# Cross attention on one core: the stores of one slot of eight move to GpSimd's queue, in three DMAs each

## The chip, the cores and the metric

One core of a Trainium2 chip runs the whole kernel. The metric is the time of the program on the chip, in microseconds (us), as the median of several runs. The profile is of one execution of the same program.

## What is computed

There are 64 independent batches of cross attention. `x` is (64, 512, 512), `ctx_1024` is (64, 77, 512), both in fp32:

```python
scores = einsum('brd,bfd->brf', x, ctx)      # 512 x 77 for each batch
weights = softmax(scores, axis=-1)
context = einsum('brf,bfd->brd', weights, ctx)
return x + context
```

## The kernel before

The host lays each batch out transposed: 128 lines (one for each partition), each with the 512 rows of x times 4 chunks of 128 features, and behind them the 77 keys. A batch is loaded in one DMA of 128 lines of 9472 B (1184 KB) and stored in one DMA of 128 lines of 8192 B (1024 KB). There are `UNROLL = 8` slots for loads (`xc_sb`) and 8 for results (`out_sb`); batch b uses slot b % 8.

A pipeline goes over the batches, written out for each engine in `step(i, t)`, with a loop over rounds of eight steps between peeled ends:

- SP (SyncE) issues all loads. `reload` (line 177) waits until all four chunks of batch b - 8 are added (`chunk_added`), which frees the slot, and issues the load of batch b. The first eight loads are issued at the start. SP also stores the last two batches by chunk (line 172).
- TensorE: `score` (L267) of batch t, `turn_ctx` (L277) and `turn_probs` (L287), which transpose keys and weights, and `attend` (L300) of batch t - 2.
- VectorE: `find_max` (L416), which runs once for each batch right after its scores, `low_ctx` and `low_probs` (L396), `invert_sum` (L424) and `add` (L391), which adds x to the context of batch t - 2 in four chunks and writes `out_sb`. `add` waits, for a slot used before, until the earlier store out of it has landed (`stored[slot]`).
- ScalarE: `exponentiate` (L358), copies out of PSUM (L323), and at the end of step t the store of batch t - 2 (`store`, L348), which waits for that batch's four chunks.
- GpSimd: in step t it waits for the load of batch t + 1, then `normalise` (L224) of batch t into `probs`, then `arrange_ctx` (L209, L210) of batch t + 1. It issues no DMA.

A DMA is spread over the core's 16 DMA engines. Its semaphore (`x_loaded`, `stored`) gets 16 increments, one after each engine's share, and every wait is for all of them. SP's DMAs are queue q1 in the profile, ScalarE's are q10.

Of the kernel before, what the change touches and what calls it, by code (L numbers as in the profile page):

```python
# [41 lines left out]
P = 128  # L42
UNROLL = 8
Q = 32
H = 64
DMA = 16
# [2 lines left out]
TILES = 4  # L49
CHUNKS = 4  # L50
LINE = 64

class Batch:
# [10 lines left out]

def cross_attention(nc, xcT, outT):
    B, _, W = xcT.shape
    K, T, C = KEYS, TILES, CHUNKS
    R = T * P
# [5 lines left out]
    PEEL = (B - 1) % UNROLL  # L75
# [3 lines left out]
    with ExitStack() as stack:  # L79
        def sbuf(name, shape, dtype=F32):  # L80
            return stack.enter_context(nc.sbuf_tensor(name, shape, dtype))
# [4 lines left out]
        def semaphore(name):  # L86
            return stack.enter_context(nc.semaphore(name))
# [6 lines left out]
        out_sb = [sbuf(f"out_sb{s}", [P, C * R]) for s in range(UNROLL)]  # L94
# [21 lines left out]
        stored = [semaphore(f"stored{s}") for s in range(UNROLL)]  # L116
# [20 lines left out]
        context_ready = semaphore("context_ready")  # L137
        chunk_added = semaphore("chunk_added")

        def tiles(bank):  # L140
            return bank[:, 0:T * K].rearrange("p (t k) -> p t k", t=T)

# [12 lines left out]
        @block.sync  # L155
        def _(sp):
            def load(b):
                if b.offset > 0:
                    sp.dma_start(xc_sb[b.slot][:], xcT[b.index]).then_inc(x_loaded[b.slot], DMA)
                    return  # L160

                sp.dma_start(xc_sb[0][:, T * R:W], xcT[0, :, T * R:W]).then_inc(first_ctx_loaded, DMA)
                for t in range(T):
                    rows = slice(t * R, t * R + R)
                    sp.dma_start(xc_sb[0][:, rows], xcT[0, :, rows]).then_inc(first_loaded[t] if t else x_loaded[0], DMA)

            def store_by_chunk(b):

                for c in range(C):
                    sp.wait_ge(chunk_added, b.index * C + c + 1)  # L170
                    part = slice(c * R, c * R + R)
                    sp.dma_start(outT[b.index, :, part], out_sb[b.slot][:, part]).then_inc(stored[b.slot], DMA)

            def reload(i, t):
                b = Batch(i, t)

                sp.wait_ge(chunk_added, (b.index - UNROLL) * C + C)
                load(b)

            for t in range(UNROLL):  # L180
                load(Batch(0, t))

            rounds = B // UNROLL - 1
            with sp.Fori(0, rounds) as i:
                for u in range(UNROLL):
                    reload(i, UNROLL + u)
            for t in range(UNROLL + rounds * UNROLL, B):
                reload(0, t)

            for t in range(B - 2, B):  # L190
                store_by_chunk(Batch(0, t))

            for s in range(UNROLL):
                by_chunk = s in ((B - 2) % UNROLL, (B - 1) % UNROLL)
                stores = len(range(s, B, UNROLL)) + (C - 1 if by_chunk else 0)
                sp.wait_ge(stored[s], stores * DMA)

        @block.gpsimd
        def _(pool):
            nc.gpsimd.memset(identity[:], 0.0).then_inc(identity_zeroed, 1)  # L200

            pool.wait_ge(identity_zeroed, 1)
            nc.gpsimd.affine_select(out=identity[:], in_=identity[:], compare_op=ALU.not_equal, fill=1.0,
                                    base=0, pattern=[[-1, P]], channel_multiplier=1).then_inc(identity_ready, 1)

            def arrange_ctx(b):

                cols, source = ctx_cols[b.parity], ctxT_sb[b.slot]
                nc.gpsimd.tensor_copy(cols[:, :, 0:K], source[:])  # L209
                nc.gpsimd.tensor_copy(cols[:, :, K:K + Z], source[:, :, Q:K]).then_inc(ctx_cols_ready, 1)  # L210

            def wait_for_sums(b):
                if b.offset >= 2:

                    pool.wait_ge(probs_turned, b.index - 1)

                pool.wait_ge(inv_sum_ready, b.index + 1)

            def normalise(b):

                scale = inv_sum[b.parity][:].unsqueeze(2)
                for cols, keys in ((slice(0, K), slice(0, K)), (slice(K, K + Z), slice(Q, K))):
                    source = exps[b.parity][:, :, keys]
                    last = nc.gpsimd.tensor_tensor(probs[b.parity][:, :, cols], source,  # L224
                                                   scale.to_broadcast(list(source.shape)), ALU.mult)
                last.then_inc(probs_ready, 1)

            def step(i, t):

                b = Batch(i, t + 1)  # L230
                pool.wait_ge(x_loaded[b.slot], b.round * DMA + DMA)
                if t >= 1:
                    pool.wait_ge(ctx_turned, b.index - 1)
                wait_for_sums(Batch(i, t))
                normalise(Batch(i, t))
                arrange_ctx(b)

            pool.wait_ge(first_ctx_loaded, DMA)
            arrange_ctx(Batch(0, 0))
            steps(pool, step, end=B - 1)  # L240
            wait_for_sums(Batch(0, B - 1))
            normalise(Batch(0, B - 1))
# [76 lines left out]
        @block.scalar  # L319
        def _(act):  # L320
            def copy(out, in_):

                return nc.scalar.activation(out, in_, ACT.Copy)  # L323

            def high_ctx(b):
                stack0, stack1 = ctx[b.parity]
                act.wait_ge(ctx_turned, b.index + 1)
                if b.offset >= 2:

                    act.wait_ge(context_ready, b.index * C - C)  # L330
                copy(stack0[:], ctx_ps[:])
                copy(stack1[3 * Q:P, :], ctx_ps[0:Q, :]).then_inc(ctx_high_ready, 1)

            def high_probs(b):
                stack0, stack1 = pT[b.parity]
                act.wait_ge(probs_turned, b.index + 1)
                copy(stack1[0:3 * Q, :], pT_ps[0:3 * Q, :])

            def complete_probs(b):
                stack0, stack1 = pT[b.parity]  # L340

                copy(stack1[3 * Q:P, :], pT_ps[0:Q, :])
                copy(stack0[2 * Q:P, :], pT_ps[2 * Q:P, :]).then_inc(probs_high_ready, 1)

            def store(b):

                act.wait_ge(chunk_added, b.index * C + C)
                act.dma_start(outT[b.index], out_sb[b.slot][:]).then_inc(stored[b.slot], DMA)  # L348

            def exponentiate(b):  # L350

                act.wait_ge(neg_max_ready, b.index + 1)
                if b.offset >= 2:

                    act.wait_ge(probs_ready, b.index - 1)
                s = b.parity
                for r in range(T):
                    last = nc.scalar.activation(exps[s][:, r, :], tiles(scores[s])[:, r, :], ACT.Exp,  # L358
                                                bias=neg_max[s][:, r:r + 1], accum_out=row_sum[s][:, r:r + 1])
                last.then_inc(exps_ready, 1)  # L360

            def step(i, t):
                if t >= 1:
                    high_probs(Batch(i, t - 1))
                exponentiate(Batch(i, t))
                if t >= 1:
                    complete_probs(Batch(i, t - 1))
                high_ctx(Batch(i, t))
                if t >= 2:
                    store(Batch(i, t - 2))  # L370

            steps(act, step, end=B)
            high_probs(Batch(0, B - 1))
            complete_probs(Batch(0, B - 1))

        @block.vector
        def _(dve):
# [6 lines left out]
            def add(b, c):  # L384

                dve.wait_ge(context_ready, b.index * C + c + 1)
                if b.offset >= UNROLL and c == 0:

                    dve.wait_ge(stored[b.slot], b.round * DMA)
                out = out_sb[b.slot][:, c * R:c * R + R].rearrange("p (t r) -> p t r", t=T)  # L390
                nc.vector.tensor_tensor(out, context[c][:].rearrange("p (t r) -> p t r", t=T),  # L391
                                        x_sb[b.slot][:, :, c, :], ALU.add).then_inc(chunk_added, 1)
# [52 lines left out]
            for c in range(2):  # L445
                add(Batch(0, B - 2), c)
# [34 lines left out]
```

## Time and profile before

| | us |
|---|---|
| median of 3 runs | 360.59 |
| lowest and highest run | 360.23, 360.66 |
| the profiled execution | 360.58 |
| its span, from first to last instruction | 358.7 |

The busy times are shares of the span. TensorE's spans overlap and their ends are modelled, so a high share doesn't say by itself that TensorE is the bound. TensorE's granted clock is 0.996 of full speed over the whole span. The transfers' share counts the core's 16 DMA engines. In the page's slices each digit is a tenth, and a slice is 9.0 us. Start times in the timeline are from the start of the span.

### The profile page before, as it was taken

To read this page: it belongs to the slowest core of one execution; us is meant where nothing else is said; L and a number is where in the kernel's file an instruction comes from. 1 tells how busy PE (TensorE), PEld (TensorE's weight loads), DVE (VectorE), ACT (ScalarE), POOL (GpSimd) and SP (SyncE) were. 2 spreads that over 40 slices of the span, in tenths; PEclk is the share of its full clock that TensorE was granted. 3 is DMA by queue.
4 is the path that set the end of the run, shared out by engine and by line. 5 is a ranking of instruction groups with operands and counts; after the bars stand their busy time and mean duration, and the time that the engine had idled before them with its cause. 6 is when DMAs were issued, how large, how long until landed. Compare 5 with 4: busy or idle time off the path is not lost.

```text
span 358.7 us, 13808 instructions
## 1 busy us (share of the span) xinstructions
PE 340.2 (95%) x5132; PEld 294.3 (82%) x5132; DVE 277.4 (77%) x519; ACT 268.1 (75%) x833; POOL 116.9 (33%) x262
## 2 busy tenths in 40 slices
PE   8899999999999999999999999999999999999972
PEld 6788888888888888888888888887888878878851
DVE  1387888878888888888888888778777787787883
ACT  1787787778778877877787788777687787776860
POOL 1432443344234324433442343242332433423310
PEclk9999999999999999999999999999999999999998
DMA  7999999999999999999999999999999999998466
GB/s 249 430 412 426 422 427 422 423 424 425 429 427 425 427 426 425 426 432 426 427 425 425 428 429 426 425 426 428 426 429 425 427 427 424 428 430 348 164 274 214
DMA packets 19888, 144.93 MB, mean 404 GB/s; under 512 B 2208, under 2 KB 2336, under 8 KB 3872
## 3 DMA queue, kind: packets, MB, share of 16 engines
q1 hardware_dynamic: 10944, 79.70, 53.4%
q10 hardware_dynamic: 8928, 65.02, 43.1%
q8 instruction: 10, 0.16, 0.2%
q14 instruction: 6, 0.05, 0.0%
HBM read 77.59 MB, written 67.11 MB: 403 GB/s over the span
## 4 chain that ended last, share of the span: by engine, by line
PE 60%; DMA 30%; DVE 3%; ACT 3%; issue 2%; POOL 0%; DVEq 0%; ACTq 0%; SPq 0%; POOLq 0%
DMA xc_sb<-xcT 30%; PE scores L267 27%; PE context L300 19%; PE pT_ps L287 7%; PE ctx_ps L277 5%; DVE out_sb L391 2%; ACT exps L358 2%; PE context L249 2%; ACT pT L323 1%; DVE pT L396 0%; POOL probs L224 0%; DVE ctx L396 0%; DVEq L79 0%; ACTq L79 0%; DVE inv_sum L424 0%
## 5 line engine op out<-in xcount | busy, mean ns | idle before, releaser
L323 ACT ACTIVATE pT<-pT_ps 96x512 fp32r<-96x512 f32 (+2 forms) x192 | 113.5, 591 | 69.5 <-PE pT_ps L287 67.2
L391 DVE TENSOR_TENSOR out_sb<-context,xc_sb 128x512 f32<-128x512 f32 x256 | 164.3, 684 | 0.5
L267 PE MATMUL scores<-xc_sb 128*64 128x77 f32 x4096 | 152.6, 231 | 6.5 <-DMA xc_sb<-xcT 6.5
L267 PEld LDWEIGHTS scores<-xc_sb 128*64 128x64 f32 x4096 | 142.6, 136 | 19.3 <-DMA xc_sb<-xcT 11.9
L224 POOL TENSOR_TENSOR probs<-exps,inv_sum 128x308 f32<-128x308 f32 (+1 forms) x128 | 73.6, 598 | 226.3 <-DVE inv_sum L424 144.5
L300 PE MATMUL context<-pT,ctx 128*128 128x512 f32 x512 | 134.2, 404 | 0.8 <-issue 0.8
L300 PEld LDWEIGHTS context<-pT,ctx 128*128 128x128 f32 x512 | 91.4, 189 | 17.9 <-issue 1.2
L358 ACT ACTIVATE exps<-scores,neg_max 128x77 f32<-128x77 f32 x256 | 78.3, 317 | 8.1 <-DVE neg_max L416 8.1
L416 DVE TENSOR_REDUCE neg_max<-scores 128x4 f32<-128x308 f32 x64 | 30.6, 479 | 64.8 <-PE scores L267 64.8
L323 ACT ACTIVATE ctx<-ctx_ps 128x512 fp32r<-128x512 f32 (+1 forms) x128 | 75.7, 591 | 2.3
L358 ACT ACTIVATION_READ_ACCUMULATOR exps<-scores,neg_max 128x1 f32 x256 | 51.1, 200 | 0.0
L396 DVE TENSOR_TENSOR pT<-pT_ps,pT 77x512 fp32r<-77x512 f32 x64 | 43.3, 677 | 1.1 <-ACT pT L323 1.0
L287 PE MATMUL pT_ps<-identity,probs 128*128 128x128 f32 x256 | 41.9, 286 | 2.2 <-DVE pT L396 2.1
L396 DVE TENSOR_TENSOR ctx<-ctx_ps,ctx 77x512 fp32r<-77x512 f32 x64 | 43.3, 677 | 0.7 <-ACT ctx L323 0.6
L277 PEld LDWEIGHTS ctx_ps<-identity,ctx_cols 128*128 128x128 f32 x256 | 31.7, 140 | 9.2 <-POOL ctx_cols L210 0.8
L277 PE MATMUL ctx_ps<-identity,ctx_cols 128*128 128x128 f32 x256 | 38.6, 273 | 0.5 <-DVE ctx L396 0.5
L287 PEld LDWEIGHTS pT_ps<-identity,probs 128*128 128x128 f32 x256 | 26.7, 140 | 8.0 <-POOL probs L224 2.7
L209 POOL COPY ctx_cols<-xc_sb 128x308 f32<-128x308 f32 x64 | 28.6, 448 | 1.6 <-DMA xc_sb<-xcT 1.6
L210 POOL COPY ctx_cols<-xc_sb 128x180 f32<-128x180 f32 x64 | 21.9, 342 | 0.0
L424 DVE RECIPROCAL inv_sum<-row_sum 128x4 f32<-128x4 f32 x64 | 11.4, 178 | 7.2 <-ACT exps L358 2.9
L249 PE MATMUL context<-ones 128*128 128x512 f32 x12 | 5.5, 642 | 1.5 <-DVE ones L379 1.5
L249 PEld LDWEIGHTS context<-ones 128*128 128x128 f32 x12 | 3.8, 327 | 2.4 <-DVE ones L379 1.5
(11 smaller groups left out, 3.9 us busy)
## 6 DMA issues: line engine op xcount, KB each, us to landing
xc_sb<-xcT SPq DMA_DIRECT2D x63, 1184.0 KB, 21.4
outT<-out_sb ACTq DMA_DIRECT2D x62, 1024.0 KB, 18.5
outT<-out_sb SPq DMA_DIRECT2D x8, 256.0 KB, 3.0
xc_sb<-xcT SPq DMA_DIRECT2D x4, 256.0 KB, 4.2
xc_sb<-xcT SPq DMA_DIRECT2D x1, 160.0 KB, 2.3
```

The costliest lines, as they stand in the source:

```text
L209: nc.gpsimd.tensor_copy(cols[:, :, 0:K], source[:])
L210: nc.gpsimd.tensor_copy(cols[:, :, K:K + Z], source[:, :, Q:K]).then_inc(ctx_cols_ready, 1)
L224: last = nc.gpsimd.tensor_tensor(probs[b.parity][:, :, cols], source, scale.to_broadcast(list(source.shape)), ALU.mult)
L267: last = nc.tensor.matmul(tiles(scores[b.parity])[h, t, :], x_sb[b.slot][:, t, c, h], ctxT_sb[b.slot][:, c, :], start=(c == 0), stop=(c == ...
L277: last = nc.tensor.transpose(ctx_ps[:, c * P:(c + 1) * P], ctx_cols[b.parity][:, c, :], identity[:])
L287: last = nc.tensor.transpose(pT_ps[:, t * P:(t + 1) * P], probs[b.parity][:, t, :], identity[:])
L300: last = nc.tensor.matmul(context[c][:], ctx[b.parity][n][:, c * P:(c + 1) * P], pT[b.parity][n][:], start=(n == 0), stop=(n == 1))
L323: return nc.scalar.activation(out, in_, ACT.Copy)
L358: last = nc.scalar.activation(exps[s][:, r, :], tiles(scores[s])[:, r, :], ACT.Exp, bias=neg_max[s][:, r:r + 1], accum_out=row_sum[s][:, r ...
L391: nc.vector.tensor_tensor(out, context[c][:].rearrange("p (t r) -> p t r", t=T), x_sb[b.slot][:, :, c, :], ALU.add).then_inc(chunk_added, 1)
L396: return nc.vector.tensor_tensor(out, value, high.bitcast(F32), ALU.subtract)
L416: nc.vector.tensor_reduce(neg_max[b.parity][:], tiles(scores[b.parity]), AX.X, ALU.max, negate=True).then_inc(neg_max_ready, 1)
```

## The change

The batches of slot 3 (3, 11, 19, ... 59, eight of 64) are no longer stored by ScalarE in one DMA but by GpSimd in three: lines 0 to 125 in full, then lines 126 and 127 with the first half of their columns, then the same two lines with the second half. GpSimd issues them at the end of its step t, for batch t - 3, after `arrange_ctx`, and waits first for the batch's four chunks. All three count on the slot's semaphore, so `stores_of` gives three stores for each batch of slot 3 where `add` and the end of SP's program wait for it. `FIRST_PARTS` and `PARTS` hold the same two halves; they differ in name only. The loads, the computation and the other stores stay as they are.

```diff
--- before.py
+++ after.py
@@ -49,6 +49,9 @@
 TILES = 4
 CHUNKS = 4
 LINE = 64
+BY_POOL = 3
+MANY = 126
+HALVES = 2
 
 
 class Batch:
@@ -137,6 +140,14 @@
         context_ready = semaphore("context_ready")
         chunk_added = semaphore("chunk_added")
 
+
+        assert B % UNROLL == 0 and BY_POOL + 3 < PEEL and BY_POOL < UNROLL - 2
+        FIRST_PARTS = (slice(0, 2 * R), slice(2 * R, C * R))
+        PARTS = (slice(0, 2 * R), slice(2 * R, C * R))
+
+        def stores_of(slot, rounds):
+            return rounds * (len(PARTS) + 1) + len(FIRST_PARTS) - len(PARTS) if slot == BY_POOL else rounds
+
         def tiles(bank):
             return bank[:, 0:T * K].rearrange("p (t k) -> p t k", t=T)
 
@@ -192,7 +203,7 @@
 
             for s in range(UNROLL):
                 by_chunk = s in ((B - 2) % UNROLL, (B - 1) % UNROLL)
-                stores = len(range(s, B, UNROLL)) + (C - 1 if by_chunk else 0)
+                stores = stores_of(s, len(range(s, B, UNROLL))) + (C - 1 if by_chunk else 0)
                 sp.wait_ge(stored[s], stores * DMA)
 
         @block.gpsimd
@@ -225,6 +236,15 @@
                                                    scale.to_broadcast(list(source.shape)), ALU.mult)
                 last.then_inc(probs_ready, 1)
 
+            def store(b):
+
+                pool.wait_ge(chunk_added, b.index * C + C)
+                parts = FIRST_PARTS if b.offset == BY_POOL else PARTS
+                for lines, cols in [(slice(0, MANY), slice(0, C * R))] + [(slice(MANY, P), part) for part in parts]:
+                    half = (cols.stop - cols.start) * 4 // HALVES
+                    nc.gpsimd.dma_start(outT[b.index, lines, cols], out_sb[b.slot][lines, cols],
+                                        max_dma_last_dim=half).then_inc(stored[b.slot], DMA)
+
             def step(i, t):
 
                 b = Batch(i, t + 1)
@@ -234,6 +254,8 @@
                 wait_for_sums(Batch(i, t))
                 normalise(Batch(i, t))
                 arrange_ctx(b)
+                if t % UNROLL == BY_POOL + 3:
+                    store(Batch(i, t - 3))
 
             pool.wait_ge(first_ctx_loaded, DMA)
             arrange_ctx(Batch(0, 0))
@@ -366,7 +388,7 @@
                 if t >= 1:
                     complete_probs(Batch(i, t - 1))
                 high_ctx(Batch(i, t))
-                if t >= 2:
+                if t >= 2 and t % UNROLL != BY_POOL + 2:
                     store(Batch(i, t - 2))
 
             steps(act, step, end=B)
@@ -386,7 +408,7 @@
                 dve.wait_ge(context_ready, b.index * C + c + 1)
                 if b.offset >= UNROLL and c == 0:
 
-                    dve.wait_ge(stored[b.slot], b.round * DMA)
+                    dve.wait_ge(stored[b.slot], stores_of(b.slot, b.round) * DMA)
                 out = out_sb[b.slot][:, c * R:c * R + R].rearrange("p (t r) -> p t r", t=T)
                 nc.vector.tensor_tensor(out, context[c][:].rearrange("p (t r) -> p t r", t=T),
                                         x_sb[b.slot][:, :, c, :], ALU.add).then_inc(chunk_added, 1)
```

## Rows read from the trace of the kernel before

**Rows 1.** The page: busy time, GB/s in 40 slices, the two data queues.

```profile
PE 340.2 (95%) x5132; PEld 294.3 (82%) x5132; DVE 277.4 (77%) x519; ACT 268.1 (75%) x833; POOL 116.9 (33%) x262
...
GB/s 249 430 412 426 422 427 422 423 424 425 429 427 425 427 426 425 426 432 426 427 425 425 428 429 426 425 426 428 426 429 425 427 427 424 428 430 348 164 274 214
...
q1 hardware_dynamic: 10944, 79.70, 53.4%
q10 hardware_dynamic: 8928, 65.02, 43.1%
```

**Rows 2.** Timeline, the row maximum of four batches: start, duration, instruction.

```profile
220.17 0.48 DVE L416 TENSOR_REDUCE neg_max<-scores 128x4 f32<-128x308 f32 x1 [0.79 <-PE scores L267]
...
225.37 0.48 DVE L416 TENSOR_REDUCE neg_max<-scores 128x4 f32<-128x308 f32 x1 [0.79 <-PE scores L267]
...
230.89 0.48 DVE L416 TENSOR_REDUCE neg_max<-scores 128x4 f32<-128x308 f32 x1 [1.13 <-PE scores L267]
...
341.76 0.48 DVE L416 TENSOR_REDUCE neg_max<-scores 128x4 f32<-128x308 f32 x1 [1.13 <-PE scores L267]
```

**Rows 3.** Waits from 215 to 320 us: total, times, longest.

```profile
POOL probs L224 <- DMA xc_sb<-xcT: 66.9, 18, 3.9
```

**Rows 4.** Two stages: five engines' busy time, then clock, transfers' share, GB/s.

```profile
0.00:20.00 20.00, 17.05 (x230) 14.07 (x231) 6.58 (x17) 9.63 (x33) 5.05 (x16) 1.00 0.91 348
...
277.50:319.80 42.30, 40.03 (x632) 34.66 (x631) 32.54 (x62) 31.73 (x97) 14.52 (x32) 1.00 1.01 427
```

**Rows 5.** DMA issues from 30 to 62, 102 to 144, 271 to 313 us.

```profile
xc_sb<-xcT SPq DMA_DIRECT2D x6, 1184.0 KB, 15.5
outT<-out_sb ACTq DMA_DIRECT2D x6, 1024.0 KB, 11.0
...
xc_sb<-xcT SPq DMA_DIRECT2D x8, 1184.0 KB, 19.4
...
xc_sb<-xcT SPq DMA_DIRECT2D x8, 1184.0 KB, 26.8
outT<-out_sb ACTq DMA_DIRECT2D x8, 1024.0 KB, 23.4
```

**Rows 6.** Transfers from 327 to 340 us, in 40 slices, and the loads' queue.

```profile
GB/s 411 382 303 306 202 80 76 54 54 403 432 454 483 378 403 432 252 29 25 25 29 25 29 25 29 29 403 407 378 454 382 454 432 303 29 25 25 25 25 25
...
q1 hardware_dynamic: 23, 0.18, 3.4%
```

**Rows 7.** The chain that ended last, its last load.

```profile
312.48 26.81 DMA xc_sb<-xcT
```

**Rows 8.** ScalarE's store issues, and the time to landing of the second.

```profile
312.46 0.37 ACTq L348 DMA_DIRECT2D outT<-out_sb  x1
...
317.99 0.34 ACTq L348 DMA_DIRECT2D outT<-out_sb  x1
...
334.65 0.34 ACTq L348 DMA_DIRECT2D outT<-out_sb  x1
...
340.19 0.34 ACTq L348 DMA_DIRECT2D outT<-out_sb  x1
...
DMA to landing us min/median/max: 22.3/22.3/22.3
```

**Rows 9.** Timeline of GpSimd and TensorE in one batch, and of batch 63.

```profile
202.73 0.49 POOL L224 TENSOR_TENSOR probs<-exps,inv_sum 128x180 f32<-128x180 f32 x1
...
204.48 0.65 PE L287 MATMUL pT_ps<-identity,probs 128*128 128x128 f32 x4
...
207.27 1.15 POOL L224 TENSOR_TENSOR probs<-exps,inv_sum 128x308 f32<-128x308 f32 x2 [3.38 <-DVE inv_sum L424]
...
340.92 0.34 POOL L210 COPY ctx_cols<-xc_sb 128x180 f32<-128x180 f32 x1
...
344.50 1.15 POOL L224 TENSOR_TENSOR probs<-exps,inv_sum 128x308 f32<-128x308 f32 x2 [3.25 <-DVE inv_sum L424]
...
346.27 0.63 PE L287 MATMUL pT_ps<-identity,probs 128*128 128x128 f32 x4 [1.67 <-DVE pT L396]
```

## The prediction

> **What bounds the kernel now.** I read the page first, then the pace of the batches, then the queues, and last the end of the loads.
>
> The page shows TensorE at 95% and the transfers at 412 to 432 GB/s from the second slice to the 36th, mostly 427, with 53.4 + 43.1 = 96.5% of the 16 engines' time in the two data queues [rows 1]. Either could be the bound, so I took the pace. VectorE's row maximum runs once a batch: it starts 5.20 us apart up to 225.37 us, then 5.52 us later, and from 230.89 to 341.76 us, over 20 batches, every 5.54 us [rows 2]. Two regimes, then: 42 batches at the compute's own pace, and 21 steps that are longer, 0.32 + 20 x 0.344 = 7.2 us in all. From 223 us on the releaser of `probs` is the load `xc_sb<-xcT`, 18 times up to 320 us [rows 3]; a batch before, it was VectorE's `inv_sum`, as in [rows 9].
>
> Why 5.54? A batch moves 1184 + 1024 KB, 2.261 MB. At 427 GB/s that is 5.29 us, 0.25 us less than the pace at which the last parts of the loads arrive. The transfers' rate is 427 GB/s in both regimes [rows 1, 4], so the mean engine needs 5.29 us a batch, and something that every load has to wait for needs 5.54. The time from a load's issue to its landing grows from 15.5 to 26.8 us and then stands still, because from there on the loads themselves hold back the next issues [rows 5]. The stretch from 327 to 340 us says what it is: after most of the load traffic is over, the rate lies at 25 to 29 GB/s for long stretches, one sixteenth of 427, and the loads' queue still holds 3.4% of 16 engines' time, about half of one engine, with packets of stores beside it [rows 6]. One engine of the sixteen is behind, by about 5% of its work (5.54 / 5.29), and it works off loads and stores in turn while fifteen stand idle. The chain agrees: the last load is under way from 312.48 to 339.29 us [rows 7], and the last 19.4 us to the end of the span are the last batches' compute and stores.
>
> So the time is: when the slow engine has done its share of load 63, plus 19.4 us. What else it does before that moment counts; what TensorE, VectorE, ScalarE and GpSimd do in the middle doesn't, as long as they stay within the 0.34 us a batch or before batch 42.
>
> **The price of a store on the slow engine.** It does eight lines of a load and eight of a store in 5.54 us, 0.693 us a pair; by bytes (8192 to 9472) a store line is 0.32 us, a store of eight lines 2.57 us. The store issued at 317.99 us (batch 56; 340.19 is 60) lands 22.3 us later, at 340.3 [rows 8]. So when load 63 lands, 64 loads and 56 stores have been done: after the eight loads at the start, one for one, with four stores still queued. Those four are done in the tail, where the transfers have room. That is worth something, and it comes from the stores' queue being as long as the loads'.
>
> **The change, part by part.**
>
> *ScalarE loses eight issues.* Each takes 0.34 us [rows 8]; ScalarE is not the bound, and would only wait for TensorE longer. 0.
>
> *GpSimd gains eight waits and 24 issues*, on a third queue. The wait on `chunk_added` is for a batch whose chunks were added a step earlier, so nothing is queued behind it. Each store is issued after `arrange_ctx` in step t, about 341.3 us for batch 59 against 334.65 us now: 6.6 us later [rows 8, 9]. The reload of the slot waits for the adds and not for the store, and the adds of eight batches later come about 33 us after the new issue, against 22.3 us to land: 0. What GpSimd needs to issue three DMAs no row shows. Lower bound: 3 x 0.34 us as on ScalarE. In the middle GpSimd is idle for 3.38 us before `probs`, and TensorE's transposes start at 204.48, 1.26 us after `probs` has ended (202.73 + 0.49) [rows 9]: 4.6 us are covered, and what goes beyond delays a compute that has 7.2 us to give away. Only the last one (batch 59, beside the last normalise) can reach the end directly. There the cover is 3.25 us of idle time plus the 0.62 us between the end of `probs` (345.65) and the start of the transpose (346.27) that waits for it [rows 9], 3.9 us. An issue of 2 us each would cost 2.1 us. I take 0, and keep +2.1 for the range. The adds are VectorE's and the loads' issues SP's: neither moves.
>
> *One store in eight leaves the queue of the other stores.* This is the term that I think decides. Served one for one, the slow engine gives the loads half its packets only while the other half has something to give; today that half is made of stores in ScalarE's queue. After the change ScalarE's queue gets 7 stores for 8 loads, and the third queue is served beside both. By load 63 the moved stores 3, 11, ... 51 are done, seven of them. To serve 56 beside them, one for each load after the eighth, ScalarE's queue would need 56, and of the batches up to 59 it is given only 52. So it runs empty, and the count of stores before load 63 lies between 56 (everything served in order of issue, cost 0) and 52 + 7 = 59 (nothing left queued, 3 x 2.57 = 7.7 us). Its queue loses a store in each round of 42 us against the loads and has four to lose, so it is empty before the seventh; but each time it is empty the loads catch up a little. I take two stores: **+5.1 us**.
>
> *The shape: 126 lines, then 2 lines twice.* The cap on the last dimension cuts every line of 8192 B in two (and the 4096 B pieces in two). What smaller packets cost a byte is bounded below by nothing (packets of 8192 and 9472 B run at 427 GB/s together) and above by the first 20 us, with 2048 B packets and the start in them, at 348 GB/s [rows 4]: 23% on seven stores of 2.57 us, 4.1 us. That stretch has the start's idle time in it, so I take 0. What matters is which engine gets which lines. 128 lines fall on 16 engines as eight each (8928 packets of ScalarE's queue are 62 x (128 + 16) [rows 1]); 126 don't divide by 16 (14 engines with nine lines each would be even), and no row of before shows such a transfer. Bounds: the slow engine gets nine lines each time (126 / 14), one more than now, 7 x 0.32 = +2.2 us; or none, 7 x 2.57 = -18 us, of which only the stall of 7.2 us and the term above can be had. Between: if the light engines are others each time, it gets its sixteenth on average, 0. I take this, as the total of bytes a round is the same and nothing in the rows ties the slow engine to the first or last lines.
>
> On this the Trainium skill (DMA: Bandwidth & Descriptors, Why a DMA increments its semaphore by 16 and not by 1) states a rule: a DMA uses the largest number of engines up to 16 that divides the outer dimension, and one from GpSimd takes so many consecutive engines from a cursor that goes round. By it 126 lines go to 14 engines, nine lines each, and the pieces to two engines each; 14 + 2 + 2 = 18, so each store starts two engines further on, and eight stores go once round the sixteen. The light pair would be another each time, and the sum would again be 0 for the shape. No row here shows the cursor.
>
> **Sum.** 360.6 (the profiled execution; span 358.7, 1.9 us outside it; the runs' median is 360.59, the same) + 5.1 + 0 + 0 = **365.7 us**. The likeliest case's own range is 361.5 (a third of a store queued less) to 370.5 (7.7 + 2.2); the bounds of the packets' and of GpSimd's price lie beyond it and I count them with the last rival.
>
> **Rivals.**
>
> *The slow engine is spared each time (22%), faster.* If the two engines that the 126 lines leave out are the same ones at every store, and the slow one is among them, it does up to 2.57 us less a store. Per round it is behind by 8 x 0.25 = 2.0 us against the mean, so this alone would close it. The stall disappears: 360.6 - 7.2 = 353.4 us, TensorE's pace to the end. It turns the sign from 5.1 / 7 = 0.73 us saved a store, a little over two lines of eight, and ends the stall from 12.3 / 7 = 1.76 us. For: 64 KB of 1104 KB a round is 5.8%, close to the 5% missing. Against: the three DMAs would have to bring any rotation back to its start each time. By another rule on the same page (same section) GpSimd's DMAs sometimes go over all 16 engines with the remainder on the last: 126 lines would be eight on fifteen and six on the last, 2 lines less, 7 x 0.64 = 4.5 us back, and if that is the slow one the time is 361.2; that is inside the next case.
>
> *No effect (15%).* The queues are served as if in order of issue, or a relief of about two lines pays for the queue effect: 360.6 us, within 0.7. For: the bytes are the same and the transfers stay full. Against: loads land 26.8 us after issue and stores after 23.4 us [rows 5], though a slot's store and its next load are issued at one moment (312.46 and 312.48) [rows 7, 8]; served in order they would land together, so the queues are served separately. The Trainium skill (same page, Rules for kernel authors) holds that spreading DMAs over issuing engines gives no bandwidth; here the rate would stay 427 GB/s, and this rival's time would be 360.6.
>
> *GpSimd is too slow at issuing (7%).* Beyond the 4.6 us covered, eight stores share the time by which the loads are late, 7.2 + 5.1 = 12.3 us, 1.5 us each: it decides from 6.1 us for three DMAs. At 2.3 us each it is 0.8 us over, eight times: 365.7 + 6 = 372 us; at 3 us each 389 us.
>
> **Chances.** Likeliest 56%, spared 22%, no effect 15%, GpSimd 7%. The measurement can tell 0.2%, 0.7 us, from no change. Faster: 22% and a small part of the middle cases, 24%. Same: 15%. Slower: 61%. The range goes from 353.0 (it takes in the spared case) to 369.5; left out are the last rival, the top of the likeliest and some of the spared case.
>
> **What would show it.** A third queue with eight stores of packets of 4 KB and less; 54 issues of ScalarE and 24 of GpSimd. The queue effect: loads' time to landing higher than 19.4 us at 102 to 144 us, ScalarE's stores' lower towards the end, and the first batch that waits for a load well before 223 us (some 30th to 40th). If instead no batch waits and the maxima stay 5.19 us apart to the end, the slow engine is spared. If the pace is again 5.54 us from about 223 us on, nothing happened. The shape: with a rotation the loads' times to landing sink once, after one of the stores, and don't stay down. GpSimd: idle time before `probs` of less than 3.4 us once in eight, and PE waiting for `probs`. I am wrong if the slow engine's loads are not what ends last, or if a queue's empty turns are worth less than I think.

## The result and the profile after

The changed kernel is slower: 363.38 us as the median of 4 runs (363.04 to 363.63) against 360.41 us of before beside it (359.61 to 360.66), a ratio of 1.0081 with a 95% interval of 1.0067 to 1.0094. The forecast was 365.7 us, so the loss is 3.0 us where 5.1 was expected. The profiled execution took 363.04 us with a span of 361.3 us, against 360.58 and 358.7 us. One kernel further down, the one without the cap, was in a slower state in four of its six runs, its profile among them, and its ratio is of the other two.

The page after: the engines' busy times, GB/s in 40 slices of 9.0 us, the three data queues, and the DMA issues (count, KB each, median us to landing).

```profile
PE 340.3 (94%) x5132; PEld 294.1 (81%) x5132; DVE 277.5 (77%) x519; ACT 267.7 (74%) x833; POOL 131.8 (36%) x286
...
GB/s 256 424 408 424 426 422 420 425 422 423 423 427 427 426 425 427 424 429 425 426 425 429 424 421 410 411 426 426 426 414 423 421 422 353 346 416 390 169 264 324
...
q1 hardware_dynamic: 10944, 79.70, 53.2%
q10 hardware_dynamic: 7776, 56.63, 37.5%
q0 software_dynamic: 2944, 8.39, 6.4%
...
xc_sb<-xcT SPq DMA_DIRECT2D x63, 1184.0 KB, 24.6
outT<-out_sb ACTq DMA_DIRECT2D x54, 1024.0 KB, 13.1
outT<-out_sb POOLq DMA_DIRECT2D x8, 1008.0 KB, 18.4
...
outT<-out_sb POOLq DMA_DIRECT2D x16, 8.0 KB, 19.4
```

The compute is what it was: PE is busy for 340.3 us against 340.2 in [rows 1]. ScalarE's queue lost 5.6 points, the third queue q0 takes 6.4. The loads' median time to landing is 24.6 us over the whole run, against 21.4 before, and that of ScalarE's stores is 13.1 us, against 18.5 before. All data packets of q0 in the trace are of 4096 B, those of the two small DMAs too; none of 2048 B is there.

The timeline after, the row maximum of some batches (one a batch; start and duration).

```profile
147.40 0.48 DVE L438 TENSOR_REDUCE neg_max<-scores 128x4 f32<-128x308 f32 x1 [0.80 <-PE scores L289]
153.06 0.48 DVE L438 TENSOR_REDUCE neg_max<-scores 128x4 f32<-128x308 f32 x1 [1.26 <-PE scores L289]
158.59 0.48 DVE L438 TENSOR_REDUCE neg_max<-scores 128x4 f32<-128x308 f32 x1 [1.14 <-PE scores L289]
...
214.04 0.48 DVE L438 TENSOR_REDUCE neg_max<-scores 128x4 f32<-128x308 f32 x1 [0.89 <-PE scores L289]
219.15 0.48 DVE L438 TENSOR_REDUCE neg_max<-scores 128x4 f32<-128x308 f32 x1 [0.80 <-PE scores L289]
...
268.13 0.48 DVE L438 TENSOR_REDUCE neg_max<-scores 128x4 f32<-128x308 f32 x1 [1.90 <-PE scores L289]
275.12 0.48 DVE L438 TENSOR_REDUCE neg_max<-scores 128x4 f32<-128x308 f32 x1 [2.59 <-PE scores L289]
...
346.42 0.48 DVE L438 TENSOR_REDUCE neg_max<-scores 128x4 f32<-128x308 f32 x1 [1.14 <-PE scores L289]
```

The first late load is that of batch 28: the step that ends at 153.06 us is 5.66 us long, the next 5.53, where before the first such step ended at 230.89 us [rows 2]. Then something comes that before didn't have: about 214 to 224 us the steps are 5.1 to 5.2 us again, and about 268 to 275 us they are 6.3 and 7.0 us. The last maximum starts at 346.42 us, 4.66 us later than before.

The DMA issues after, of 102 to 144 us, and the waits of GpSimd in the whole run (total, times, longest).

```profile
xc_sb<-xcT SPq DMA_DIRECT2D x8, 1184.0 KB, 24.9
outT<-out_sb ACTq DMA_DIRECT2D x7, 1024.0 KB, 14.1
outT<-out_sb POOLq DMA_DIRECT2D x1, 1008.0 KB, 18.4
```

```profile
POOL probs L235 <- DVE inv_sum L446: 110.5, 36, 7.8
POOL probs L235 <- DMA xc_sb<-xcT: 105.5, 28, 5.2
```

From 102 to 144 us the loads took 24.9 us where they took 19.4 before [rows 5], and ScalarE's stores 14.1 us where they took 15.9. `probs` waited for a load 28 times.

The chain that ended last, after: its last load and its last instruction.

```profile
317.70 26.25 DMA xc_sb<-xcT
...
357.09 0.60 DVE out_sb L413
```

Load 63 landed at 317.70 + 26.25 = 343.95 us against 339.29 us [rows 7]: **4.66 us later, where 5.1 were forecast**. But the span ends 17.35 us after that, and not 19.4. The missing 2.0 us are in the wait for the last stores. Here are SP's waits for stores and the GB/s of the tail, before (339 to 359 us, 0.5 us a slice) and after (341 to 362 us, 0.525 us a slice):

```profile
SPq L196 <- DMA outT<-out_sb: 4.7, 2, 2.4
```

```profile
SPq L207 <- DMA outT<-out_sb: 2.5, 1, 2.5
```

```profile
GB/s 33 16 33 49 459 360 410 393 393 49 82 33 33 16 197 360 508 311 475 299 373 307 352 82 381 369 373 299 365 377 381 393 176 33 29 25 25 16 0 0
```

```profile
GB/s 36 16 34 18 31 31 16 47 94 374 468 343 390 273 289 297 304 328 320 359 430 390 429 406 410 359 363 316 402 386 386 394 375 375 379 300 66 0 0 0
```

Before, the last slices read 33, 29, 25, 25, 16: for 2.5 us one engine alone is at work, at 1/16 of 427 GB/s, and SP waits for stores twice, 4.7 us in all. After, the rate falls from 300 to 66 to 0, all engines end together, and SP waits once, 2.5 us. The 17.35 us can be seen only in a kernel like this one, where the slow engine isn't what ends last; whole stores, below, give 17.3 us again (361.7 - 344.42). So the kernel before had two ends that were nearly level: load 63 plus 17.35 us (339.29 + 17.35 = 356.6), and the slow engine's whole work (358.7). The change moved the first to 361.3 us, past the second: 361.3 - 358.7 = 2.6 us, the 4.66 less 2.0 of distance.

The trace also has the time of each of the 16 increments of a load's semaphore, and so shows the late engine by itself. For load 63 the fifteenth increment came at 328.50 us before and the sixteenth at 339.29; in the change at 332.45 and 343.95. One engine is 10.8 us behind all others, and 11.5 us in the change. From load to load that last increment comes 5.54 us later before. In the change it comes after 2.9 and 3.5 us for loads 40 and 41, and after 2.8 and 3.9 us for loads 56 and 57: ScalarE's queue had nothing left on that engine and the loads had nearly all of its turns. This is the catching up that the timeline shows from 214 us on.

GpSimd's own part, from the timeline after:

```profile
213.36 1.94 POOL L245 DMA_DIRECT2D outT<-out_sb  x3
216.64 1.14 POOL L235 TENSOR_TENSOR probs<-exps,inv_sum 128x308 f32<-128x308 f32 x2 [1.34 <-DVE inv_sum L446]
```

Three DMAs are issued in 1.94 us, and GpSimd still waits 1.34 us for `inv_sum` before the next `probs`, where it waited 3.38 us [rows 9]. In the tail (345.86 to 347.80 us) it is the same: 1.38 us are left before 349.17 us.

### The profile page after: what moved, and what is told of

It is laid out like the page before. It is cut to its first block, busy times and chain, and to the rows that moved or that the text cites. A ratio compares the mean times of both kernels' runs of the same rounds, so it can differ in the third digit from the quotient of the medians.

```text
span 361.3 us, 13854 instructions
## 1 busy us (share of the span) xinstructions
PE 340.3 (94%) x5132; PEld 294.1 (81%) x5132; DVE 277.5 (77%) x519; ACT 267.7 (74%) x833; POOL 131.8 (36%) x286
## 3 DMA queue, kind: packets, MB, share of 16 engines
q0 software_dynamic: 2944, 8.39, 6.4%
## 4 chain that ended last, share of the span: by engine, by line
PE 50%; DMA 40%; DVE 3%; ACT 3%; issue 2%; SPq 1%; DVEq 0%; ACTq 0%
DMA xc_sb<-xcT 40%; PE scores L289 24%; PE context L322 16%; PE pT_ps L309 6%; PE ctx_ps L299 4%; DVE out_sb L413 2%; ACT exps L380 2%; ACT pT L345 1%; SPq L176 0%; DVE pT L418 0%; DVE ctx L418 0%; DVEq L82 0%; ACTq L82 0%; DVE inv_sum L446 0%; SPq L173 0%
## 5 line engine op out<-in xcount | busy, mean ns | idle before, releaser
L245 POOL DMA_DIRECT2D outT<-out_sb x24 | 15.6, 653 | 0.0
## 6 DMA issues: line engine op xcount, KB each, us to landing
xc_sb<-xcT SPq DMA_DIRECT2D x63, 1184.0 KB, 24.6
outT<-out_sb ACTq DMA_DIRECT2D x54, 1024.0 KB, 13.1
outT<-out_sb POOLq DMA_DIRECT2D x16, 8.0 KB, 19.4
```

## The experiments

Each ratio is to the kernel before on the same chip. The landings and rates of a trace are set beside the one trace of before, which is from another run and for most kernels from another chip. In the diffs only the lines that matter are shown. "Engine 14 and 15" and the like count engines from the place where GpSimd's first DMA is taken to begin.

**Whole stores from GpSimd: the queue without the shape.**

```diff
-                for lines, cols in [(slice(0, MANY), slice(0, C * R))] + [(slice(MANY, P), part) for part in parts]:
-                    half = (cols.stop - cols.start) * 4 // HALVES
-                    nc.gpsimd.dma_start(outT[b.index, lines, cols], out_sb[b.slot][lines, cols],
-                                        max_dma_last_dim=half).then_inc(stored[b.slot], DMA)
+                nc.gpsimd.dma_start(outT[b.index], out_sb[b.slot][:]).then_inc(stored[b.slot], DMA)
```

> GpSimd stores the batches of slot 3 in one DMA of 128 lines with no cap, so the shape is that of before and only the queue is new. Theory (the third queue takes turns away from the loads on the slow engine): nearly all of the loss stays, 362.5 to 365 us, load 63 lands 3 to 5 us later than before, and batches wait for loads from about batch 28 on. Rival (the shape, smaller packets or the nine lines, costs the time): 360.4 us, within 0.7, and the waits begin at batch 42 again.

363.37 us, ratio 1.0085 [1.0064, 1.0106], against 363.38 us of the change. The third queue alone gives the whole loss, and the shape of the three DMAs adds nothing to the total. The last load of its chain:

```profile
318.23 26.19 DMA xc_sb<-xcT
```

It lands at 344.42 us, 5.1 us later than before. The waits begin at another place (168.68 us is the first long step, batch 31 rather than 28) but end alike.

What a store in the third queue does can be read on the late engine. The last increment of a load comes 5.5 us after that of the load before, and once for each of GpSimd's stores seen there (batches 19, 27, 35 and 51) 8.29, 8.07, 8.32 and 8.21 us after it; batch 43's is spread over two loads. That is 2.5 to 2.8 us more for eight lines, where the prediction had 2.57. While all three queues have something, the loads get one turn in three and not one in two.

**Four slots of eight.** GpSimd stores the batches of slots 0 to 3 whole.

```diff
-                if t % UNROLL == BY_POOL + 3:
+                if 3 <= t % UNROLL <= BY_POOL + 3:
-                if t >= 2 and t % UNROLL != BY_POOL + 2:
+                if t >= 2 and not 2 <= t % UNROLL <= BY_POOL + 2:
```

> GpSimd stores the batches of slots 0 to 3 whole, in one DMA each, four times as many as with slot 3 alone (363.4 us). Theory (loads lose turns only until all stores issued so far are done, three stores more before load 63 at most): load 63 lands no more than 7.7 us later than before (339.3 us), up to 347 us, and the end up to 366 us, less than twice the loss of one slot. Rival (each store that GpSimd issues costs its own 0.4 us): four times the loss, 372 us.

363.44 us, ratio 1.0081 [1.0062, 1.0099]: four times the stores, the same loss. There is a ceiling, as the theory has it, and the price doesn't add up store by store. The issues of the page of this kernel:

```profile
xc_sb<-xcT SPq DMA_DIRECT2D x63, 1184.0 KB, 22.6
outT<-out_sb POOLq DMA_DIRECT2D x32, 1024.0 KB, 11.0
outT<-out_sb ACTq DMA_DIRECT2D x30, 1024.0 KB, 13.4
```

Load 63, issued at 317.57 us, lands 25.6 us later, at 343.2 us, 3.9 us later than before and well inside the 7.7. At the end of this kernel the loads are no longer late: the last maximum is at 346.89 us, near the change's 346.42, because of the batches that waited earlier.

**Later issue, old queue.** ScalarE issues the stores of slot 3 one step later. They come right behind those of slot 4; the expectation wrongly says ahead of them.

```diff
-                if t >= 2:
+                if t >= 2 and t % UNROLL != 5:
                     store(Batch(i, t - 2))
+                if t % UNROLL == 6:
+                    store(Batch(i, t - 3))
```

> Before, with ScalarE issuing the stores of slot 3 one step later, right ahead of those of slot 4, in its own queue. Only the later issue is tried. Theory: the queue of the slow engine is still full of stores, so nothing changes: 360.4 us within 0.7. Rival (the later issue of these stores is what moves the time): 362 us or more.

360.28 us, ratio 0.9988 [0.9976, 1.0000]: no loss for a delay of one step, 5.5 us; GpSimd's is 6.6 us. So a later issue by itself is not the cause. The time is as expected, but not the way to it. The issue of load 63 and its time to landing, then GB/s of 336 to 359 us (0.575 us a slice):

```profile
309.40 0.33 SPq L159 DMA_DIRECT2D xc_sb<-xcT  x1
...
DMA to landing us min/median/max: 26.8/26.8/26.8
```

```profile
GB/s 28 28 43 285 385 413 442 427 385 413 370 442 86 57 456 456 413 413 281 328 378 111 378 371 335 363 356 374 395 143 29 25 25 25 25 25 25 29 0 0
```

Load 63 lands at 336.2 us, 3.1 us earlier than before, and yet the span is 358.7 us again, with one engine alone for the last 4.6 us (29, 25, ... 29). Part of the 3.1 us was there early: load 31 landed at 158.75 us against 161.61. Here 55 stores had landed before load 63, one less than before.

**One queue for loads and stores.** SP issues each store right after the load into the same slot.

```diff
                 load(b)
+                store(Batch(i, t - UNROLL))
```

> Before, with all stores issued by SP, each right after the load into the same slot, so loads and stores are served in order of issue by one queue. Theory (what counts is how many stores the slow engine does before load 63): 55 of them instead of 56, so load 63 lands some 2.6 us earlier, near 336.7 us, and waits for loads begin later than batch 42; the tail is longer by about as much, since the slow engine has one store more to do in it: 358.5 to 361 us. Rival (the order of loads and stores on the slow engine doesn't matter): load 63 lands at 339.3 us within 0.5.

360.88 us, ratio 1.0000 [0.9983, 1.0017]. The last load of the chain, and GB/s of 336 to 360 us (0.6 us a slice):

```profile
308.22 28.12 DMA xc_sb<-xcT
```

```profile
GB/s 27 27 41 410 410 410 423 55 55 68 27 27 314 423 369 423 331 386 348 89 379 365 341 345 355 393 362 102 27 20 27 24 27 24 27 24 27 24 7 0
```

Load 63 lands at 308.22 + 28.12 = 336.3 us; 336.7 were worked out from one store less ahead of it. With the other kernels, and over different chips, the landing of load 63 follows the stores that landed before it: 55 of them and 336.2 or 336.3 us (later issue, one queue), 56 and 339.3 us (before), 57 and 343.2 us (four slots), 58 and 344.0 or 344.4 us (the change, whole stores). The time doesn't follow, since the slow engine is alone for the last 6.6 us. That is the other side of the change: the fewer stores ahead of load 63, the longer that engine works at the end. Its total is the floor: 358.7 us before and with the later issue, 359.8 us here.

**Fixed light engines, in phases.** `PARTS` becomes one piece, `(slice(0, C * R),)`, and `FIRST_PARTS` one, two, five or eight pieces, so that the cursor that the prediction takes into account comes back after each store and the light pair is fixed.

```diff
-        PARTS = (slice(0, 2 * R), slice(2 * R, C * R))
+        PARTS = (slice(0, C * R),)
```

> The last two lines go in one DMA, not in two halves, so a store takes 14 + 2 = 16 turns of GpSimd's cursor and the two light engines should be the same ones at each store. Theory (a cursor goes round, one fixed engine is slow): if the light pair holds the slow engine the waits for loads vanish and the time is 352 to 356 us; if it doesn't, the slow engine gets nine lines at each store and the time is 365 to 369 us. Rival (engines are not chosen by a cursor, or which engine is slow changes): as the change, 363.4 us within 0.7.

> The first store in two halves, all later ones in one DMA of the two lines: the light pair is fixed from the second store on, and two engines further on than with one part throughout. Theory: of this kernel and the one with one part throughout at most one can be fast (352 to 356 us); the other, or both, are slower than the change, 365 to 369 us. Rival (no cursor): both alike, 363.4 us.

> The first store's last two lines in five pieces, all later ones in one DMA: the light pair is fixed, ten engines further on than with one part throughout and eight further than the shifted kernel. Those two were both slower than the change (366.1 and 366.9 us). Theory (one fixed engine is slow, the cursor goes round): six pairs are left, and if this one holds the slow engine the waits for loads vanish and the time is 352 to 356 us; otherwise 365 to 368 us again. Rival (a store by GpSimd costs what it costs, whichever engines are light): 365 to 368 us for any pair.

> As the one-part kernel, with the first store's two lines in eight pieces, so that engines 12 and 13 (counted as before) are the light pair from the second store on. They are the only ones of the sixteen that no kernel so far has spared. Theory (one fixed slow engine, a cursor that goes round): it must be one of these two; it gets one line of eight at each of seven stores, some 15 us less work than with nine lines, the waits for loads vanish and the time is 352 to 356 us. Rival (stores of this form cost some 3 us more than whole ones, whichever engines they spare): 366 to 368 us, as for the other three pairs; then the order of the engines, or their being fixed, is not what I take it for.

The times: 366.12, 366.91, 367.35 and 366.56 us, ratios 1.0166 [1.0140, 1.0192], 1.0190 [1.0160, 1.0221], 1.0205 [1.0175, 1.0234] and 1.0173 [1.0146, 1.0199]. All four are some 3 us slower than the change. None is fast. (Five pieces are 14 + 10 = 24 turns, so that pair lies eight engines from the one-part kernel's and six from the shifted one's; the expectation has ten and eight.)

The traces show why. Here is the row maximum while the store of batch 27 is served, in the change and then in the kernel with one part:

```profile
175.29 0.48 DVE L438 TENSOR_REDUCE neg_max<-scores 128x4 f32<-128x308 f32 x1 [1.19 <-PE scores L289]
180.85 0.48 DVE L438 TENSOR_REDUCE neg_max<-scores 128x4 f32<-128x308 f32 x1 [1.17 <-PE scores L289]
186.41 0.48 DVE L438 TENSOR_REDUCE neg_max<-scores 128x4 f32<-128x308 f32 x1 [1.16 <-PE scores L289]
192.13 0.48 DVE L438 TENSOR_REDUCE neg_max<-scores 128x4 f32<-128x308 f32 x1 [1.34 <-PE scores L289]
```

```profile
175.91 0.48 DVE L438 TENSOR_REDUCE neg_max<-scores 128x4 f32<-128x308 f32 x1 [1.04 <-PE scores L289]
182.54 0.48 DVE L438 TENSOR_REDUCE neg_max<-scores 128x4 f32<-128x308 f32 x1 [2.23 <-PE scores L289]
189.51 0.48 DVE L438 TENSOR_REDUCE neg_max<-scores 128x4 f32<-128x308 f32 x1 [2.57 <-PE scores L289]
195.34 0.48 DVE L438 TENSOR_REDUCE neg_max<-scores 128x4 f32<-128x308 f32 x1 [1.43 <-PE scores L289]
```

The steps are 5.56, 5.56 and 5.72 us in the change, and 6.63, 6.97 and 5.83 us with one part. The increments say the same of the late engine. In the change four of the five stores that can be seen there (batches 19, 35, 43, 51) hold its loads up by 3.0 to 3.4 us each, which fits nine lines beside the 2.5 to 2.8 us of eight, and batch 27's by 0.2 us: at that store the late engine was nearly spared. In the four one-part kernels all five stores hold it up (by 2.7 to 3.6 us in the first of them), so it was in the light pair at none of them. One spared store is worth some 3 us, of the 2.7 to 4.0 us between them and the change.

**Four light engines.** From the second store on 108, 4 and 16 lines, which gives four engines two lines and twelve engines ten.

```diff
+                    pieces = [(slice(0, 108), whole, 4096), (slice(108, 112), whole, 4096), (slice(112, P), whole, 4096)]
```

> Three light pairs were tried and none held the slow engine (366.1, 366.9, 367.4 us). Here, from the second store on, GpSimd sends 108 lines (nine each on 12 engines), 4 lines (one each on the other four) and 16 lines (one each on all): four engines get two lines of eight, the others ten, and 12 + 4 turns bring the cursor back. The first store's pieces set the phase so that, counting from the light pair of the one-part kernel as engines 14 and 15, engines 2 to 5 are light. Theory (one fixed slow engine): if it is among these four, seven stores give back six lines of 0.32 us each, 13 us, and the waits for loads vanish: 352 to 356 us. If it isn't, it gets two lines more than in whole stores, +4.5 us: 366 to 370 us. Rival (the extra cost of such stores is in their form, whichever engine is slow): 366 to 370 us in every phase.

> The same with engines 8 to 11 light. 352 to 356 us if the slow engine is among them, otherwise 366 to 370 us. At most one of the two phases can be fast if one engine is slow.

369.07 and 368.67 us, ratios 1.0233 [1.0211, 1.0256] and 1.0216 [1.0189, 1.0243]. Over whole stores that is 5.5 us on average for two lines more at each of seven stores, and it was 2.8 to 4.0 us for one line more: 0.4 to 0.6 us a line against the 0.32 us that I had. The increments bear out two lines more: every store holds the late engine's loads up by 3.3 to 3.7 us. So the cost goes with the lines that fall on the late engine. With the pairs above, all sixteen engines as I count them should have been spared once, and the late one never was. That another engine became as late as the one spared is ruled out: in each of these six kernels a single engine is 11 to 14 us behind the other fifteen at load 63. Either the slow engine isn't the same one on every chip (the six ran on four chips), or the order or the start of the cursor isn't what I take it for. This stays open.

**In turn.** Both the 126 and the 2 lines in halves, alternately: 14 + 2 + 14 + 2 turns.

```diff
-                for lines, cols in [(slice(0, MANY), slice(0, C * R))] + [(slice(MANY, P), part) for part in parts]:
+                for lines, cols in [(lines, part) for part in parts for lines in (slice(0, MANY), slice(MANY, P))]:
```

> The same bytes and the same halves of the last two lines as in the change, but the 126 lines go in halves too, and in turn: 126 lines, 2 lines, 126 lines, 2 lines. That is 14 + 2 + 14 + 2 turns, so by the cursor the light pair is the same in both halves and at every store, as in the one-part kernel. Theory (what made the one-part kernels 3 to 4 us slower than the change is that their light engines stay the same and the slow engine always has nine lines): 365.5 to 367.5 us. Rival (their loss is from the undivided piece of two lines, and halves are cheap): as the change, 363.4 us within 0.7. A part of up to 1 us may come from the fourth DMA and the shorter pieces.

367.14 us, ratio 1.0169 [1.0145, 1.0194]. The halves of the last two lines are those of the change, and still it is 3 us slower, so what the one-part kernels lost is not in the size of that piece. The sum of the turns, 16 or 32 against 18, is what the five slower kernels have in common, and here too the late engine is held up at every one of the five stores. A part of up to 1 us may come from the fourth DMA.

**Without the cap.** `HALVES = 1`.

> The three DMAs of the change without the cap on the last dimension. If 126 lines without a second dimension go over all 16 engines with the remainder on the last (eight lines on fifteen engines, six on the last), the slow engine saves two lines of eight at each store if it is the last one: about 3 us less than the kernel with whole stores, 360 to 361.5 us. If the slow engine is another one: as whole stores from GpSimd, within 1 us. If the smaller packets of the change cost time, this one is faster than the change in either case.

The ratio is 1.030 [1.0255, 1.0342], from two runs of 369.64 and 372.68 us. Neither of the two outcomes I gave came. The third queue's rows, of this kernel and of whole stores:

```profile
q0 software_dynamic: 1664, 8.39, 8.2%
```

```profile
q0 software_dynamic: 1152, 8.39, 5.6%
```

The same 8.39 MB took 8.2% of the engines' time against 5.6%, and 6.4% in the change; the 8.2% are from the one profile of this kernel, an execution of 377.94 us, and no profile of its faster runs is there to compare. By the times the cut is worth some 2%: the kernel without it is the slower one. Why 126 uncut lines are dear stays open; which lines lie together on an engine may change too.

## Why the prediction was right, and which step missed

*The bound.* Right for load 63: one engine of the sixteen is late, by 10.8 us before, as the increments show. That nothing but load 63 decides the end was wrong (the tail, below).

*The queue term, +5.1 us.* Right in place and nearly in size for load 63: 4.66 us in the change, 5.1 us with whole stores. It was taken as two stores more that are done before load 63. The issues and landings after bear this out (issue; then the time to landing of the one at 328.07 us, and of the one at 333.73 us):

```profile
328.07 0.34 ACTq L370 DMA_DIRECT2D outT<-out_sb  x1
...
DMA to landing us min/median/max: 13.8/13.8/13.8
...
333.73 0.34 ACTq L370 DMA_DIRECT2D outT<-out_sb  x1
...
DMA to landing us min/median/max: 12.0/12.0/12.0
```

Batch 57's store, issued at 328.07 us, landed at 341.9 us, and batch 58's, issued at 333.73, at 345.7 us. When load 63 landed, 58 stores (0 to 57) were done, against 56 before [rows 8], and one store was queued instead of four. The four-slot kernel showed the ceiling and the later issue that a delay alone costs nothing. That two stores more, and not one or three, would be done was chosen between bounds without being worked out, and in that there was luck.

*The tail, "plus 19.4 us".* This step failed, and it is the main reason why the kernel lost 3.0 us and not 5.1. I wrote that the four queued stores "are done in the tail, where the transfers have room". Fifteen engines have room there; the slow one doesn't, and 2.0 of the 19.4 us were its own. The sum treated as a constant what was the larger of two ends. It should have been 358.7 us against 339.3 + 5.1 + 17.35 = 361.75 us: +3.0 us, a time of 363.6 us. The 17.35 us come from the trace after, but a row of before would have shown that there was something to take off: the GB/s of the tail, with one engine alone for 2.5 us.

*The shape, 0.* Right as a total, 363.38 us against 363.37 us for whole stores, and in the way it was argued: nine lines at four of five stores, and at one of them the late engine nearly spared. The bounds were of a fair size on the side of loss: +2.2 us for nine lines each time, measured +2.8 to +4.0. On the side of gain nothing was found. On the Trainium skill's rule (DMA: Bandwidth & Descriptors, Why a DMA increments its semaphore by 16 and not by 1) the times agree in one thing: with 18 turns a store costs as a whole one, with 16 or 32 it costs 3 us more. The trace agrees that the late engine is light at some stores of the change and not at others. No run shows which engine is where.

*GpSimd's issues, 0.* Right: 1.94 us for three, of 3.38 us of idle time; the lower bound was 1.0 us.

*ScalarE, smaller packets, later issue, 0 each.* The later issue cost nothing in its kernel's time, though load 63 landed 3.1 us earlier there, which I had not expected. The other two were not tested by themselves; that whole stores take as long as the change, with the nine lines and the spared store accounted for, leaves little for them.

*The signs.* Waits for loads began at batch 28 and not at 30 to 40; the loads' time at 102 to 144 us was above 19.4 us; the stores' time fell to 11 to 14 us. One sign was no good: the short recovery that I had taken for a mark of the shape (the steps of 5.1 to 5.3 us about 214 to 224 us) is there with whole stores too, from batch 35 to 44, so it comes from the queue. The rival that was given most, a spared engine (22%), did not come, and "no effect" is refuted by the change, whole stores and four slots, each with an interval clear of 1.

## What to carry to other kernels

When the transfers are full, ask what is queued in front of the load that matters, on the engine that is last. A store sent through a queue of its own isn't extra bandwidth: it goes past stores that could have waited, and the loads pay for it. When the end is the larger of two chains, write both into the sum; a change that moves one of them gets only what lies beyond the other.

## What was new about the hardware

- One DMA engine of sixteen was slower than the others without any DMA of GpSimd in the kernel: 5.54 against 5.29 us a batch before, and alone at the end with the later issue and with one queue. In every trace but the one without the cap, its increment for load 63 came 10.8 to 16.0 us after the fifteenth. The Trainium skill (DMA: Bandwidth & Descriptors, Latency and other measured facts) has engines 7 and 15 as usually slower and gives, as a best guess, the descriptor rings of GpSimd's DMAs as the cause. Before has no DMA from GpSimd and has a slow engine all the same, and no run here shows that engine's number.
- GpSimd issued a DMA of 252 pieces of 4096 B and two small ones in 1.94 us, 0.56 to 0.94 us each.
- On the late engine a load's share took 5.54 us with one queue of stores beside it, up to 8.3 us with two, and 2.8 us when the stores' queue was empty. So a queue that runs empty gives its turns away at once: after about 214 us the loads caught up over five batches (steps of 5.1 to 5.3 us) and were late again afterwards by up to 1.8 us in one step.
- 126 lines of 8192 B uncut took 8.2% of the engines' time for 8.39 MB (in its one profile), cut in two 6.4%, and 128 uncut lines 5.6%.
